# Graph attention with residual and layer norm on eight cores: target terms spread by TensorE, residual and bias loaded later

### What is the reference?

```python
h_prime = (x @ weight.T).reshape(n, heads, f_out)        # n 8192, heads 4, f_out 32
alpha_src = jnp.sum(h_prime * att_src, axis=-1)
alpha_dst = jnp.sum(h_prime * att_dst, axis=-1)
C = alpha_src[None, :, :] + alpha_dst[:, None, :]
adj_t = adj_matrix.T[..., None]                          # 0 or 1, 8192 x 8192
tau = adj_t * jnp.exp(jnp.maximum(0.2 * C, C))
att_weights = tau / jnp.sum(tau, axis=1, keepdims=True)
z = jnp.einsum('mnh,nhf->mhf', adj_t * att_weights, h_prime)
x = _layernorm(x + z.reshape(n, heads * f_out) + bias, axis=-1)
```

### Which lines change?

The terms of the first two heads no longer go to DRAM and back: TensorE multiplies x with one column of the weights broadcast to 128 columns, so that the target's term comes out in every partition, and ScalarE and VectorE copy half each into `d_bc`. The other two heads' terms come from `d_col` by a transpose and still go over DRAM. GpSimd's queue begins with the adjacency. The residual is loaded when the last unit of adjacency has landed (it was the seventeenth), and the bias is added behind the second cast (it was ahead of the first). Four units in place of three are signed early, and the early signs and compares begin at chunk 4 in place of 7.

```diff
-    RES_AT = 16
+    RES_CAST = CAST_FROM + 1
+    TURN_AT = 3
...
-    EARLY_COMPARES = ((7, 0, 0), (8, 0, 1), (9, 1, 0), (10, 1, 1), (11, 2, 0), (12, 2, 1), (13, 3, 0), (14, 3, 1))
-    EARLY_SIGNS = ((7, 0), (8, 0), (10, 1), (11, 1), (13, 2), (14, 2))
+    EARLY_COMPARES = ((4, 0, 0), (5, 0, 1), (6, 1, 0), (7, 1, 1), (9, 2, 0), (10, 2, 1), (11, 3, 0), (13, 3, 1))
+    EARLY_SIGNS = ((4, 0), (5, 0), (7, 1), (8, 1), (10, 2), (11, 2), (13, 3), (14, 3))
...
-    EARLY_SIGNED = 3
+    EARLY_SIGNED = 4
...
# SP
+            sp.wait_ge(drows_copied, 1)
+            sp.dma_start(d_spread, d_rows[:, :]).then_inc(drows_stored, 16)
             sp.wait_ge(drows_stored, 16)
             sp.wait_ge(a_loaded[SPREAD_AT], 16)
-            sp.dma_start(d_bc[:, HP:HEADS, :], d_spread[HP:HEADS, :].partition_broadcast(P)).then_inc(dbc_loaded[1], 16)
-            sp.wait_ge(a_loaded[RES_AT], 16)
+            sp.dma_start(d_bc[:, HP:HEADS, :], d_spread.rearrange("(h b) p -> h (b p)", h=HEADS)[HP:HEADS, :]
+                         .partition_broadcast(P)).then_inc(dbc_loaded, 16)
+            sp.wait_ge(a_loaded[UNITS - 1], 16)
             sp.dma_start(x_res[:, :, :], x_own.rearrange("(b p) f -> p b f", p=P)).then_inc(res_loaded, 16)
...
# TensorE
+            def spread_target(h, half):
+                nc.tensor.matmul(ps[:, 2 + half, :], w_rhs[:, ROW + h:ROW + h + 1].to_broadcast([P, P]),
+                                 x_all[:, half * PIECE:(half + 1) * PIECE], start=True, stop=True).then_inc(dbc_ready, 1)
...
-                if c < PASSES:
-                    nc.tensor.matmul(ps[0:HEADS, 2 + c, :], w_rhs[:, ROW:DCOLS], x_all[:, c * PIECE:(c + 1) * PIECE],
-                                     start=True, stop=True).then_inc(drows_ready, 1)
+                if c < OWN // PIECE:
+                    spread_target(0, c)
...
+                if c == OWN // PIECE - 1:
+                    pe.wait_ge(dbc_scalar, 1)
+                    spread_target(1, 0)
+                    pe.wait_ge(dbc_vector, 1)
+                    spread_target(1, 1)
+                if c == TURN_AT:
+                    pe.wait_ge(consts_ready, 1)
+                    pe.wait_ge(dcol_copied, BLKS // CH)
+                    nc.tensor.transpose(ps[0:HEADS * BLKS, 0, 0:P], d_col[:, :, :].rearrange("p h b -> p (h b)"),
+                                        ident[:, :]).then_inc(drows_ready, 1)
...
# ScalarE, and the same on VectorE with bank 3
+            def copy_target(h):
+                act.wait_ge(dbc_ready, 2 * h + 1)
+                nc.scalar.copy(d_bc[:, h, 0:PIECE], ps[:, 2, :]).then_inc(dbc_scalar, 1)
...
# GpSimd
-            pool.wait_ge(drows_copied, PASSES)
-            pool.dma_start(d_spread, d_rows[:, :]).then_inc(drows_stored, 16)
-            pool.wait_ge(drows_stored, 16)
-            pool.dma_start(d_bc[:, 0:HP, :], d_spread[0:HP, :].partition_broadcast(P)).then_inc(dbc_loaded[0], 16)
             pool.wait_ge(x_loaded[ADJ_X], 16)
...
-            pool.wait_ge(res_loaded, 16)
-            pool.dma_start(x_res[:, :, :], bias.partition_broadcast(P).unsqueeze(1).to_broadcast([P, BLKS, FEAT]),
-                           accum_op=ALU.add).then_inc(res_biased, 16)
-
             for n in range(CAST_FROM, PASSES * VCHUNKS):
                 pool.wait_ge(units_done, (n - NV + 1) * VU)
                 pool.wait_ge(f_ready, n + 1)
                 pool.dma_start(vals[:, n % NV, 0, :, :].rearrange("p t w -> p (t w)"),
                                fbuf[:, n % NF, :, :, :].rearrange("p q k v -> p (q k v)")).then_inc(hi_cast, 16)
+                if n == RES_CAST:
+                    pool.wait_ge(res_loaded, 16)
+                    pool.dma_start(x_res[:, :, :], bias.partition_broadcast(P).unsqueeze(1).to_broadcast([P, BLKS, FEAT]),
+                                   accum_op=ALU.add).then_inc(res_biased, 16)
```

More of the change, by code:

```diff
@@ L138, in gat_residual_layernorm @@
         d_col = sb("d_col", [P, HEADS, BLKS], F32)
-        d_rows = sb("d_rows", [HEADS, OWN], F32)
-        d_spread = nc.dram_tensor("d_spread", (HEADS, OWN), F32).ap()
+        d_rows = sb("d_rows", [HEADS * BLKS, P], F32)
+        d_spread = nc.dram_tensor("d_spread", (HEADS * BLKS, P), F32).ap()
         w_m = sb("w_m", [P, HEADS, BLKS], F32)
@@ L183, in gat_residual_layernorm @@
         drows_stored = sem("drows_stored")
-        dbc_loaded = [sem(f"dbc_loaded{i}") for i in range(PASSES)]
+        dbc_loaded = sem("dbc_loaded")
+        dbc_ready = sem("dbc_ready")
+        dbc_scalar = sem("dbc_scalar")
+        dbc_vector = sem("dbc_vector")
         h_ready = sem("h_ready")
@@ L296, in _ @@
                 last.then_inc(h_ready, 1)
+                if c == OWN // PIECE - 1:
[8 more added lines that the diff above has]
+                                        ident[:, :]).then_inc(drows_ready, 1)
+            pe.wait_ge(drows_copied, 1)
             pe.wait_ge(mx_ready, 1)
@@ L307, in open_block @@
                 elif b == 2:
-                    pe.wait_ge(drows_copied, PASSES)
+                    pe.wait_ge(dbc_scalar, HP)
+                elif b == 3:
+                    pe.wait_ge(dbc_vector, HP)
                 elif b == HBANK:
@@ L368, in sign @@
                                             ACT.Sign, bias=s_all[:, at:at + 1], saturate=False)
+            def copy_target(h):
+                act.wait_ge(dbc_ready, 2 * h + 1)
+                nc.scalar.copy(d_bc[:, h, 0:PIECE], ps[:, 2, :]).then_inc(dbc_scalar, 1)
             turn = 0
             for c in range(CHUNKS):
-                if c < PASSES:
-                    act.wait_ge(drows_ready, c + 1)
-                    nc.scalar.copy(d_rows[:, c * PIECE:(c + 1) * PIECE], ps[0:HEADS, 2 + c, :]).then_inc(drows_copied, 1)
+                if c == 0:
+                    copy_target(0)
                 act.wait_ge(h_ready, c + 1)
@@ L382, in _ @@
                                tiles[:, :, :, 0:ROW].rearrange("p b t (s w) -> p b t s w", s=PASSES)).then_inc(h_copied, 1)
+                if c == OWN // PIECE - 1:
+                    copy_target(1)
+                if c == TURN_AT:
+                    act.wait_ge(drows_ready, 1)
+                    nc.scalar.copy(d_rows[:, :], ps[0:HEADS * BLKS, 0, 0:P]).then_inc(drows_copied, 1)
                 for at, k in EARLY_SIGNS:
@@ L385, in _ @@
                         j, h = scalar_pairs(k)[turn % 2]
-                        act.wait_ge(s_copied, 2)
-                        act.wait_ge(dbc_loaded[0], 16)
+                        act.wait_ge(s_copied, (k * UT + j) // CH + 1)
+                        act.wait_ge(dbc_scalar, h + 1)
+                        act.wait_ge(dbc_vector, h + 1)
                         last = sign(k, j, h)
@@ L425, in _ @@
                 if k == UNITS:
-                    act.wait_ge(dbc_loaded[1], 16)
+                    act.wait_ge(dbc_loaded, 16)
                 signs(k)
@@ L516, in negate_s, with copy_target @@
                 return nc.vector.tensor_scalar(neg_s[:, at], s_all[:, at], -1.0, None, ALU.mult)
+            def copy_target(h):
+                dve.wait_ge(dbc_ready, 2 * h + 2)
+                nc.vector.tensor_copy(d_bc[:, h, PIECE:OWN], ps[:, 3, :]).then_inc(dbc_vector, 1)
             loads = 0
@@ L524, in _ @@
                     loads += 1
+                if c == 1:
+                    copy_target(0)
                 dve.wait_ge(h_copied, c + 1)
@@ L538, in _ @@
                         j, h = vector_pairs(k)[pair]
-                        dve.wait_ge(dbc_loaded[0], 16)
+                        dve.wait_ge(dbc_scalar, h + 1)
+                        dve.wait_ge(dbc_vector, h + 1)
                         last = compare(k, [(j, h)])
@@ L615, in compare_unit @@
                 if k == UNITS:
-                    dve.wait_ge(dbc_loaded[1], 16)
+                    dve.wait_ge(dbc_loaded, 16)
                 compare(k, vector_pairs(k)).then_inc(compared, 1)
```

### What does the profiler show before the change?

The page is one execution under the profiler, slowest core; times in us unless marked ns, Lnnn a source line. Parts: engine busy times, 40 slices in busy tenths (PEclk is TensorE's granted clock), DMA queues, the critical chain, the costliest instruction groups (busy, mean ns, idle before and its releaser), DMA issues.

```text
span 256.7 us, 7352 instructions; the slowest of 8 cores (254.0 to 256.7 us)
## 1 busy us (share of the span) xinstructions
PE 212.6 (83%) x3289; PEld 208.5 (81%) x3289; DVE 206.0 (80%) x310; ACT 204.1 (80%) x227; POOL 29.3 (11%) x59
## 2 busy tenths in 40 slices
PE   8870858989999999997949006999999999999960
PEld 6670848979999999996949006999999999999960
DVE  2561798999999999979899005999999999990893
ACT  2531865999999999999999993799999999950231
POOL 2129119200000000010000000000100000000121
PEclk9997595999999999999997755899999999999995
DMA  6999999999999999999821231202022022000011
GB/s 122 291 342 135 84 85 87 90 85 89 112 180 84 89 102 98 103 85 89 76 22 20 19 46 21 45 4 42 4 45 45 3 45 43 3 3 3 3 43 41
DMA packets 10880, 18.77 MB, mean 73 GB/s; under 512 B 1116, under 2 KB 4316, under 8 KB 10592
## 3 DMA queue, kind: packets, MB, share of 16 engines
q0 software_dynamic: 6832, 11.87, 46.8%
q1 hardware_dynamic: 3728, 6.23, 9.3%
q10 hardware_dynamic: 288, 0.20, 0.2%
HBM read 41.03 MB, written 0.54 MB: 162 GB/s over the span
## 4 chain that ended last, share of the span: by engine, by line
PE 42%; ACT 23%; DVE 13%; issue 12%; DMA 6%; another core or an unknown queue 1%; POOLq 0%; POOL 0%; DVEq 0%; ACTq 0%
PE ps L333 24%; ACT mask L367 19%; PE ps L329 13%; DVE mask L499 4%; DMA d_bc<-d_spread 3%; DVE mask L510 3%; PE ps L294 3%; DMA d_spread<-d_rows 3%; ACT vals L402 2%; DVE fbuf L607 2%; PE ps L269 1%; DVE vals L599 1%; PE ps L287 1%; ACT hp L381 0%
## 5 line engine op out<-in xcount | busy, mean ns | idle before, releaser
L333 PE MATMUL ps<-vals,mask 128*128 128x132 f16 x2048 | 185.7, 223 | 14.7 <-issue 14.7
L367 ACT ACTIVATE mask<-d_bc,s_all 128x1024 fp8e4<-128x1024 f32 x166 | 174.6, 1136 | 14.1 <-DMA d_bc<-d_spread 8.3
L333 PEld LDWEIGHTS ps<-vals,mask 128*128 128x128 fp8e4 x2048 | 162.3, 98 | 14.9 <-issue 14.9
L329 PE MATMUL ps<-vals,x_all 128*128 128x132 f16 x512 | 91.0, 223 | 5.1 <-DVE mask L510 5.1
L329 PE MATMUL ps<-vals,adj_low 128*128 128x132 f16 x512 | 92.9, 225 | 1.1 <-DVE mask L510 1.1
L499 DVE TENSOR_SCALAR mask<-d_bc,neg_s 128x1024 fp8e4<-128x1024 f32 x90 | 65.3, 745 | 7.4 <-DMA d_bc<-d_spread 7.4
L329 PEld LDWEIGHTS ps<-vals,x_all 128*128 128x128 fp8e4 x512 | 49.8, 97 | 5.5 <-DVE mask L510 5.5
L329 PEld LDWEIGHTS ps<-vals,adj_low 128*128 128x128 fp8e4 x512 | 50.7, 99 | 1.3 <-DVE mask L510 1.3
L510 DVE SCALAR_TENSOR_TENSOR mask<-mask,x_all 128x1024 int32<-128x1024 int32 x32 | 38.8, 1216 | 4.3 <-DMA x_all<-in_adj 3.4
L510 DVE SCALAR_TENSOR_TENSOR mask<-mask,adj_low 128x1024 int32<-128x1024 int32 x32 | 38.9, 1216 | 0.1
L599 DVE TENSOR_TENSOR vals<-fbuf,vals 128x1056 f16<-128x1056 f32 (+1 forms) x16 | 19.4, 1215 | 16.0 <-DMA vals<-fbuf 16.0
(11 more groups left out here) (87 smaller groups left out, 72.3 us busy)
## 6 DMA issues: line engine op xcount, KB each, us to landing
adj_low<-in_adj POOLq DMA_DIRECT2D x16, 256.0 KB, 29.3
x_all<-in_adj POOLq DMA_DIRECT2D x16, 256.0 KB, 65.8
x_all<-in_xT SPq DMA_DIRECT2D x6, 512.0 KB, 10.1
vals<-fbuf POOLq DMA_DIRECT2D x7, 264.0 KB, 3.6
x_all<-in_xT SPq DMA_DIRECT2D x4, 256.0 KB, 8.6
d_bc<-d_spread POOLq DMA_DIRECT2D x1, 1024.0 KB, 8.9
d_bc<-d_spread SPq DMA_DIRECT2D x1, 1024.0 KB, 11.7
x_res<-in_x_own SPq DMA_DIRECT2D x1, 512.0 KB, 32.4
```

Source lines behind the costliest of these rows:

```text
L329: nc.tensor.matmul(ps[:, b, HP * 2 * PW:SETS * 2 * PW].rearrange("p (l h v) -> p l h v", l=2, h=HP), adj_unit(u)[:, j, m], v.rearrange("p ...
L333: last = nc.tensor.matmul(ps[:, b, h * 2 * PW:(h + 1) * 2 * PW].rearrange("p (l w) -> p l w", l=2), mask8[:, k % NMASK, h, j, m], v[:, :, ...
L367: return nc.scalar.activation(mask8[:, k % NMASK, h, j, :], d_bc[:, i * HP + h, :], ACT.Sign, bias=s_all[:, at:at + 1], saturate=False)
```

### How fast was the old version?

| what | us |
|---|---|
| three timed runs, median (lowest to highest) | 260.96 (260.62 to 274.34) |
| profiled execution, its own time | 258.4 |
| span of its slowest core (core 7) | 256.7 |
| PE (TensorE) busy | 212.6 |
| DVE (VectorE) busy | 206.0 |
| ACT (ScalarE) busy | 204.1 |
| POOL (GpSimd) busy | 29.3 |

### Did it help?

Slower: a run takes 1.6% more time than it did.

The changed kernel takes 264.28 us (median of 4 runs, 263.55 to 265.23), against 261.94 us before (4 runs). The ratio is 1.0158 with a 95% interval of 1.0124 to 1.0191: about 4 us slower.

What follows compares the result with a forecast made beforehand. It took the saturated DMA feeding the first pass and TensorE's stops in head and second pass as bounds: 260.8 less 9, 1 and 1, written as 249.5 us; forecast 249 us, 8 times in 10 between 239 and 254.

Steps and rivals of the forecast that it cites:

- the hole would open again, later, with 12 to 16 us: Second pass: TensorE's hole of 14.8 us at 142 us reopens later, 12 to 16 us long, with the third cast waiting inside.
- the adjacency would end 9 us earlier: First pass, DMA saturated: without the targets' 8.9 us broadcast ahead of it, the adjacency and the pass end about 9 us earlier.
- the stop of 8.8 us in the head goes away: Head: TensorE stands still 8.8 us for targets going through DRAM; spreading them itself takes four 1 us products and 0.6 us copies.
- The two terms of 1 us: Sum: 1 us less for the first cast no longer waiting, 1 us less for the residual's load leaving the saturated stretch.
- the stop is an instruction fetch behind the bias: Second pass: TensorE had masks and values at the 14.8 us hole but no instructions, their fetch standing behind the bias DMA.
- the third cast and the fetch would stall one after the other: Second pass, strongest way to no gain: both stalls in sequence cost 8 us more, giving 257 us; no chance of its own.
- the hole closes and the time is about 240 us: Second pass, rival: no fetch falls badly, ScalarE's signs pace the pass, about 240 us; no chance of its own.

### Why was the prediction wrong?

Predicted were 249 us and a gain of 4.6%; measured were 264.28 us and a loss of 1.6%. The sum was 260.8 us less 9 for an earlier end of the adjacency, less 1 for a cast and less 1 for the residual's load; that is 249.8 us and not the 249.5 us written. The step that failed is the 9 us.

**The main cause of the measured time.** The DMA that adds the bias reads one row of 512 bytes 1024 times, and while it runs, for 16 to 30 us from issue to landing behind the adjacency, TensorE's instructions hardly come. The change moved it and did not shorten it. Without it the changed kernel took 250.13 us; with the same DMA fed from 1024 different rows it took 250.43 us. And the move itself costs: with the late residual and bias alone, in the kernel before, the time was 263.23 us, 1.1% more than before (0.2 to 1.9%), and the holes in TensorE had grown from a mean of 10.7 us to 16.5 us. The rest of the 1.6% was not taken apart.

**That the hole would open again, later, with 12 to 16 us: right in kind, sized too low, and then not charged.** It reopened after 2000 products on all eight cores, with 14.3 to 19.1 us on six of them. The sum charged nothing for a growth. On core 3 it grew from 13.3 to 17.1 us, and two cores that had 4.0 and 3.0 us before had 14.3 and 14.7 us after and became the slowest. On core 3 the growth is not the bias: its packets ran for 27.4 us before and for 24.6 us after, and the pause of the fetch went from 30.7 to 29.0 us. But TensorE lasted 19.7 us from the start of its last fetch before, with a wait of 4.1 us for masks among them, and 14.3 us after, at its full pace. A hole is the pause less that time, plus the 2.2 to 2.4 us that TensorE took to go on, and it came out longer because the bias now falls where TensorE waits for nothing else. On the two slowest cores the bias did take longer, 26.1 us of packets in place of 16.2 and 13.5 us; why it is quick on some cores and not on others was not settled.

**That the adjacency would end 9 us earlier: wrong, and this is the step that made the sum wrong.** Its last packet ended 1.0 us earlier (130.0 against 131.0 us, means of eight cores). The prediction read the 8.9 us from issue to landing of the broadcast as time taken from the DMA. 1 MB at the 342 GB/s that the DMA of the kernel before reached while it loaded x (core 3, 18 to 20 us) is an estimated 3 us; by that estimate the rest of the 8.9 us was latency and sharing with x and the first adjacency. Against those 3 us the new head leaves the DMA nearly idle from about 24 to 28 us (share 0.36, then 0.20), for GpSimd holds back 14 units until the last load of x has landed, and that landing is itself later, with two units now running beside x: the 14 are issued from 26.2 us against 18.9 us on core 3. The load of the residual, which waits for the last unit, was issued at 130.3 us in the changed kernel, and at 125.3 us with GpSimd's wait moved three loads forward. It was issued at 129.8 us with the old head and at 129.5 us with the new one and no bias, so the new head moved it by 0.3 us there, and by 1.3 us on the other chip (127.2 against 128.5 us, bias out).

**That the stop of 8.8 us in the head goes away: right, and worth less.** The transpose of the maxima, near the end of the head, began at 32.3 us in place of 35.1 us on core 3: 2.8 us earlier, and not 8.8 us, as x now came later. With the bias out, the old head took 253.68 us and the new one 250.43 us on one chip. That is its value once nothing covers it; with the bias in, it didn't show, as cores at full clock wait for the adjacency in the first pass (VectorE 9.7 us in 9 waits on core 3).

**The two terms of 1 us,** for the first cast and for the residual out of the saturated stretch: the first cast did land 3 us after its issue, but TensorE did not stand still for it before; the fetch stopped it. The second was of the right size where it was aimed: with the residual's load and the bias moved alone, the last packet of the adjacency ended at 129.5 us in place of 131.0 us. The time did not fall by it, as the holes grew by more.

**That the stop is an instruction fetch behind the bias: held.** Four kernels in which this row is not read 1024 times have no such stop on any of their 32 cores. On core 3 of the changed kernel no instruction packet started between 144.8 and 173.9 us, the DMA of the bias landed at 174.6 us (146.2 plus 28.4), and TensorE went on at 176.3 us. The Trainium skill (DMA: Bandwidth & Descriptors, Queues, rings and completion order) says that each DMA engine takes its queues in turn, packet by packet. By that rule a fetch would wait for a packet only; the trace disagrees here, as the fetch that was due some 7.6 us after 144.8 us came 0.7 us before the whole DMA had landed. The measurement decides, and which part of the DMA system holds the fetch back was not found. The hold is not strict: with the new head alone, one core got a fetch at 143.4 us, 14 us before its bias landed.

**The two rivals.** That the third cast and the fetch would stall one after the other, for 8 us more, did not come: on core 3 the cast landed at 176.6 us (160.3 plus 16.3), 0.3 us after TensorE had gone on, and TensorE had no further stop of over 0.6 us. The other was that the hole closes and the time is about 240 us. The change didn't close it; with the bias left out it was closed, and the time was 250.13 us, so a closed hole was worth some 10 us less than that rival said.

### What carries over to other kernels?

When TensorE stops with its inputs ready and the profile says "issue", count its products up to the stop on several cores: equal counts, or counts a block apart, point to missing instructions. Then look for the packets of the instruction queue in that stretch and for the DMA in flight there. Moving that DMA moved the hole here, and made it longer where TensorE had no other wait to spend the pause on; what removed it was not reading one short row of DRAM again and again (the same 512 KB from different rows cost nothing). And a time to landing is no occupancy: take from a saturated DMA only bytes over its rate, and check what will be queued at the moment at which the removed transfer used to fill it.

### What did the runs show of the hardware?

- The source's rows matter far more than accumulation. 512 KB as 1024 rows of 512 bytes landed after 6.8 to 7.5 us from different rows with accumulation, and after 15.7 to 28.0 us from one row without it.
- The one-row read has two speeds. Its 1024 packets, added into the residual, took 13.5 to 16.2 us on some cores and 23.0 to 29.7 us on others. Cores 0 and 1 were the quick ones in the profile of before, cores 6 and 7 in three others, all eight in one and none in one. What decides was not found, nor whether it matters that all cores read their row at about the same time.
- In the changed kernel TensorE made 247 to 260 more products from the start of the last instruction packet to its stop, about two blocks of 128. That took 14.3 to 14.8 us on cores 2 to 5 and 17.2 to 17.4 us on the others, where the granted clock was 0.81 (cores 0 and 7, 145 to 162 us). It went on 2.2 to 2.5 us after the next packet had started.
- In the changed kernel without bias and gap, cores 0, 1 and 4 to 7 were granted a steady 0.81 from 44 to 171 us, and cores 2 and 3, on the same die as 0 and 1, the full 1.00 in most of that time. A core at 0.81 made 890 products in 60 us, against 1038 at full clock, and gained nothing from an earlier adjacency.
